# Moving the reciprocal square root of a group normalisation from GpSimd's power function to a Newton chain on VectorE

**Trace summary.** One profiled execution on the slowest core, in us unless ns is written; L12 is line 12 of the kernel. 1 busy time (PEld: TensorE's weight loads), 2 busy tenths in 40 slices (PEclk: granted clock), 3 DMA queues, 4 the chain that ended last, 5 costly groups with the idle time before them and its releaser, 6 DMA issues.

```text
span 2659.7 us, 38760 instructions
## 1 busy us (share of the span) xinstructions
PE 2556.3 (96%) x11424; PEld 1005.4 (38%) x11424; DVE 1981.6 (75%) x2624; ACT 1088.5 (41%) x1801; POOL 1157.4 (44%) x980
## 2 busy tenths in 40 slices
PE   5999999999999999999999999977999999999998
PEld 2333333333333333333333333322344444444443
DVE  5887787787787778777878868777558958958614
ACT  3455455455545545545554554443323132132100
POOL 4366466556556656655654664644103003003000
PEclk9999999999999999999999999988999999999999
DMA  5234153251423415324243340621353654733533
GB/s 154 71 81 115 61 131 85 59 134 59 114 81 95 115 45 136 88 66 119 61 117 90 95 106 20 169 96 29 128 206 138 240 186 141 279 137 140 190 114 156
DMA packets 209764, 308.97 MB, mean 116 GB/s; under 512 B 80273, under 2 KB 129553, under 8 KB 209553
## 3 DMA queue, kind: packets, MB, share of 16 engines
q1 hardware_dynamic: 209552, 306.36, 38.3%
HBM read 202.88 MB, written 52.69 MB: 96 GB/s over the span
## 4 chain that ended last, share of the span: by engine, by line
PE 87%; DVE 8%; issue 2%; ACT 1%; POOL 1%; DMA 1%; SPq 0%; DVEq 0%; ACTq 0%; POOLq 0%
PE bank L794 28%; PE bank L701 16%; PE bank L679 14%; PE bank L636 12%; PE bank L654 7%; PE bank L646 5%; DVE nmax L1206 3%; PE bank L668 2%; DVE prob_sum L1200 1%; ACT prob L877 1%; PE bank L695 1%; PE bank L662 1%; DVE tab_mem L1287 1%; DVE tab_mem L1286 0%; DVE val L1223 0%
## 5 line engine op out<-in xcount | busy, mean ns | idle before, releaser
L1206 DVE TENSOR_REDUCE nmax<-bank 128x1 f32<-128x512 f32 x1024 | 661.1, 683 | 253.2 <-PE bank L654 245.0
L877 ACT ACTIVATE prob<-bank 128x512 f32<-128x512 f32 x1024 | 556.1, 596 | 639.1 <-PE bank L679 633.0
L794 PE MATMUL bank<-v,u_slab 128*128 128x512 f16 x3456 | 746.9, 379 | 0.0
L1034 POOL TENSOR_TENSOR prob_sum<-prob_sum,prob 128x512 f32<-128x512 f32 x360 | 524.7, 1457 | 399.0 <-ACT prob L877 397.6
L701 PE MATMUL bank<-prob,val 128*64 128x512 f32 x2048 | 499.2, 605 | 0.0
L794 PEld LDWEIGHTS bank<-v,u_slab 128*128 128x128 f16 x3456 | 338.1, 98 | 407.0 <-issue 0.8
L654 PE MATMUL bank<-k_a,q_a 128*128 128x512 f16 x1024 | 387.4, 384 | 24.5 <-DVE nmax L1206 18.0
L1200 DVE TENSOR_TENSOR prob_sum<-prob_sum,prob 128x512 f32<-128x512 f32 x360 | 368.8, 1025 | 12.2 <-DVE shift L1216 8.9
L679 PE MATMUL bank<-q_a,k_a 128*128 128x512 f16 x1024 | 316.7, 383 | 13.7 <-ACT prob L877 12.0
L679 PE MATMUL bank<-q_b,k_b 128*128 128x512 f16 x1024 | 307.0, 382 | 0.9 <-DMA q_b<-shift 0.8
L701 PEld LDWEIGHTS bank<-prob,val 128*64 128x64 f32 x2048 | 132.8, 137 | 252.0 <-issue 218.5
(11 more groups left out here) (127 smaller groups left out, 2652.7 us busy)
## 6 DMA issues: line engine op xcount, KB each, us to landing
u_slab<-u_scratch SPq DMA_DIRECT2D x72, 1024.0 KB, 5.0
tile<-x_scratch SPq DMA_DIRECT2D x34, 1024.0 KB, 7.1
xs<-x SPq DMA_DIRECT2D x28, 1024.0 KB, 5.5
u_scratch<-u_w SPq DMA_DIRECT2D x96, 192.0 KB, 2.7
q_a<-qk_hi SPq DMA_DIRECT2D x64, 256.0 KB, 4.9
den_sb<-recip_scratch SPq DMA_DIRECT2D x128, 128.0 KB, 2.9
x_scratch<-xr SPq DMA_DIRECT2D x16, 1024.0 KB, 4.4
xr<-x SPq DMA_DIRECT2D x15, 1024.0 KB, 7.9
```

The source lines that it names most:

```text
L794: mm = pe.matmul(bank_at(pos, co)[:].rearrange("p (i n) -> p i n", i=2), slab[:, l, c, co * P:(co + 1) * P], image[v][:, 2 * c:2 * c + 2, ...
L877: act.activation(prob[:, (2 * u + e) % 8], sc_bank[bank_turn(s * 16 + 2 * u + e, 16 * HPI)[0]][:], ACT.Exp, scale=float(D) ** -0.5).then_i ...
L1034: nc.gpsimd.tensor_tensor(acc, in0, prob[:, (2 * kc + 1) % 8], ALU.add).then_inc(s1["sum1"], 1)
L1206: dve.tensor_reduce(nmax[:, m // 2, m % 2:m % 2 + 1], src[:], AX.X, ALU.max, negate=True)\
```

**Starting point.**

| | before |
|---|---|
| median of 3 runs | 2661.53 us (2660.56 to 2663.59) |
| profiled execution, its own time | 2661.53 us |
| its span | 2659.7 us |
| TensorE busy | 2556.3 us, 96% |
| VectorE busy | 1981.6 us, 75% |
| ScalarE busy | 1088.5 us, 41% |
| GpSimd busy | 1157.4 us, 44% |
| TensorE in 60 to 1700 us | busy 1610.37 of 1640 us |
| TensorE in 2000 to 2380 us, three windows | busy 380.00 of 380 us |
| first `root` on GpSimd | first operation starts at 14.41 us, the last (0.20 us) at 19.69 us |
| GpSimd ahead of it | two memsets, over at 7.95 us |
| `ve` for image 0 on VectorE | starts at 14.09 us, 0.16 us |

**Computes.**

```python
def _gn(v, G=32, eps=1e-5):
    B_, C_, H_, W_ = v.shape
    g = v.reshape(B_, G, C_ // G, H_, W_)
    m = jnp.mean(g, axis=(2, 3, 4), keepdims=True)
    s = jnp.var(g, axis=(2, 3, 4), keepdims=True)
    return ((g - m) / jnp.sqrt(s + eps)).reshape(v.shape)

x = x + attention(_gn(x), Wq, bq, Wk, bk, Wv, bv)      # 8 heads of 64
x = x + masked_conv3x3(_gn(x), weight, bias, mask_weight, filter)
```

**Patch.**

`root` and the constant tile `fixed` are removed. `finish` on VectorE now goes on itself: a shift and a multiply-add on the bits of `ve` give a first guess of the reciprocal square root, four Newton steps of three operations each refine it, and a last operation writes `nbias`. That is 15 operations on VectorE after `ve`, each behind a wait for the one before it, in place of eight on GpSimd; the semaphore's total goes from 8 steps after `ve` to 15. The call sites of `root` on GpSimd go, and so does GpSimd's wait between its memsets, so that its memsets follow one another.

```diff
-ROOT_STEPS = 8
+MAGIC = float(0x5F3759DF)
...
             def finish(src, release):
-                chain(dve.scalar_tensor_tensor(out=ve[:, 0:cols], in0=src[:, 0:cols], scalar=EPS, in1=gmv[:, 0:cols, 1],
+                v, t0, t1, rs = ve[:, 0:cols], nt[:, 0, 0:cols], nt[:, 1, 0:cols], rstd[:, 0:cols]
+                chain(dve.scalar_tensor_tensor(out=v, in0=src[:, 0:cols], scalar=EPS, in1=gmv[:, 0:cols, 1],
                                                op0=ALU.add, op1=ALU.add))
                 sync()
                 dve.sem_inc(release, 1)
-                step.n += ROOT_STEPS
+                chain(dve.tensor_scalar(t0.bitcast(I32), v.bitcast(I32), 1, None, ALU.logical_shift_right))
+                sync()
+                chain(dve.tensor_scalar(rs.bitcast(I32), t0.bitcast(I32), -1.0, MAGIC, ALU.mult, ALU.add))
+                for _ in range(4):
+                    sync()
+                    chain(dve.tensor_tensor(t0, rs, rs, ALU.mult))
+                    sync()
+                    chain(dve.scalar_tensor_tensor(out=t1, in0=t0, scalar=-0.5, in1=v,
+                                                   op0=ALU.mult, op1=ALU.mult))
+                    sync()
+                    chain(dve.scalar_tensor_tensor(out=rs, in0=t1, scalar=1.5, in1=rs,
+                                                   op0=ALU.add, op1=ALU.mult))
+                sync()
+                chain(dve.scalar_tensor_tensor(out=nbias[:, 0:cols], in0=gmv[:, 0:cols, 0], scalar=-1.0, in1=rs,
+                                               op0=ALU.mult, op1=ALU.mult))
...
-        def root(signal, start, cols):
...
-                    if s == 1 and u == 6 and more:
-                        root(s_stat, (img + 2) * STAT_STEPS, NC)
-                    if s == 3 and u == 5 and not more:
-                        root(s2["stat2_step"], S2_STEPS, K8)
...
                 nc.gpsimd.memset(k_b[half][D:P], 0.0).then_inc(s1["kb_clear"], 1)
                 nc.gpsimd.memset(q_b[half][D:P], 0.0).then_inc(s1["kb_clear"], 1)
-                if half == 0:
-                    pool.wait_ge(s1["kb_clear"], 2)
-                    for k, value in enumerate((-0.5, 1.5, -1.0)):
-                        nc.gpsimd.memset(fixed[:, k], value).then_inc(s1["fixed_set"], 1)
-                    pool.wait_ge(s1["fixed_set"], 3)
-                    root(s_stat, STAT_STEPS, NC)
-                    pool.wait_ge(s_stat, STAT_STEPS)
...
             for pair in range(1, PAIRS):
-                root(s2["stat2_step"], S2_STEPS * (pair + 1), K8)
                 for n in range(K8):
                     mask_tile(pair, n)
```

More of the change, by code:

```diff
@@ L159, in build @@
         mwf = sb(top, "mwf", [P, NC], F32)
-        fixed = sb(top, "fixed", [P, 3, K8], F32)
         ident = cst[:, C_ID:C_ID + P]
@@ L175, in build @@
             "w_loaded0", "w_loaded1", "w_hi_done", "w_split", "x_loaded", "x_first0", "x_first1", "x_first2",
-            "x_first3", "xr_loaded0", "xr_loaded1", "kb_clear", "fixed_set", "xn_ready", "xn_hi", "xn_split",
+            "x_first3", "xr_loaded0", "xr_loaded1", "kb_clear", "xn_ready", "xn_hi", "xn_split",
             "qk_ready", "qk_out", "qk_full", "qk_split", "qk_moved", "ring_full", "ring_free",
@@ L215, in statistics @@
+                sync()
+                chain(dve.scalar_tensor_tensor(out=nbias[:, 0:cols], in0=gmv[:, 0:cols, 0], scalar=-1.0, in1=rs,
+                                               op0=ALU.mult, op1=ALU.mult))
             return moments, aggregate, centre, finish
         def stat_steps(cols):
-            return 2 * cols, 3 * cols, 3 * cols + 3, 3 * cols + 3 + 1 + ROOT_STEPS
+            return 2 * cols, 3 * cols, 3 * cols + 3, 3 * cols + 3 + 3 + 12 + 1
         _, STAT_AGG, STAT_DEV, STAT_STEPS = stat_steps(NC)
```

**Effect.** Slower: a run takes 0.88% more time than it did.

The changed kernel takes 2684.28 us (2684.02 to 2689.76, 4 runs) against 2662.1 us (2660.56 to 2663.59, 4 runs): a ratio of 1.0088, with a 95% interval of 1.0074 to 1.0103. It is 22 us slower. The forecast was 2663.4 us, from 2657 to 2670 us.

The account below looks back on a forecast made before the run. The prediction took TensorE, 96% busy at full clock, as the bound. Start 0, attention +1.4, first pair +0.5 and later pairs 0 summed to +1.9 us, so 2663.4 us, range 2657 to 2670 us.

Parts of the forecast that it names:

- the chain should last 15 x 0.20 = 3.0 us: Square-root operations moved to VectorE: 15 dependent small operations starting 0.20 us apart should take 3.0 us in all.
- Images: Seven attention uses: VectorE stops 3 us at u = 6, costing TensorE 0.2 us each, +1.4 us in all.
- The rival: Slower: chain operations queue behind memsets and additions, 4 us at start, 1 us per image, 2673 us; any slower outcome 0.15.
- The start: Before TensorE's first projection: nbias 2.6 us earlier, but operations may wait for memsets; put at 0, from -2.6 to +4.
- The first pair: Convolution's first pair, ScalarE waiting for nbias: nbias about 0.7 us earlier, shift row delayed by 3 us, together +0.5 us.
- The second half of the term: First pair of the convolution: the shift row is delayed by 3 us, within a term of +0.5 us.
- The later pairs: Convolution pairs after the first: TensorE busy throughout, split_v moves by 3 us, the norm comes 1 us sooner; effect 0.

**Why the prediction was wrong.**

**The main cause.** The 15 small operations on VectorE, 3.1 us when GpSimd is quiet, took 7.9 us in each of the seven image places (the uses in the attention after the first) and 6.3 us at the first pair of the convolution, since GpSimd had five operations (three at the first pair) on SBUF, the engines' shared on-chip memory, in a row at that very time and each of them held up one operation of the chain: 0.8 to 1.3 us for an operation that otherwise takes 0.16 us. VectorE's row maxima, sums and splits stand behind the chain in its program, so they came up to 8 us late, and TensorE ran dry: in a window of 3 us behind each chain in the attention it was busy for 1.0 to 1.7 us, where in the kernel before, as far behind `ve`, it was busy for 2.5 to 3.0 us. The proof is that the same instructions on VectorE, with GpSimd only made to wait until they were over, gave 2662.28 us in place of 2684.28 us (ratio to the kernel before 1.0001, 0.9992 to 1.0011). The counterproof leaves GpSimd's operations as they are and keeps the running value in PSUM, the memory of TensorE's results, so that the chain reads at most one operand from SBUF: 3.0 us per chain beside the same GpSimd operations, and 2665.28 us. In these two kernels 3.6 and 3.8 us of the difference to 2684.28 us are a gain at the start; the seven image places, which lost 19.1 us in the changed kernel, lost 4.5 us with GpSimd waiting and 6.4 us with the chain through PSUM.

The Trainium skill, "SBUF — State Buffer", section "Who interferes with whom", says that a VectorE instruction with two SBUF inputs contends with a GpSimd instruction that reads SBUF, and one with at most one SBUF input, outside the two-port modes, does not. The traces agree: 1.19 us with two inputs from SBUF beside a GpSimd operation of 1.26 us, 0.16 us with one of them in PSUM beside one of 1.27 us.

**The step that failed: "the chain should last 15 x 0.20 = 3.0 us".** The 0.20 us came from two operations at 13 us, when GpSimd had nothing to do. The count and the step were right for a quiet GpSimd (3.1 us); the term was mis-sized by 4.8 us per image. The forecast did say that GpSimd's additions may stretch the chain, but its sum has only 0.2 us of TensorE's time per image for the whole stop. The trace of the kernel before had the better witness, the same two small operations in an image, and GpSimd beside them:
```profile
569.86 0.92 DVE L204 TENSOR_TENSOR dm<-mv,gmv 128x4 f32<-128x4 f32 x1 [0.15 <-DVE gmv L201]
570.81 0.83 DVE L206 TENSOR_TENSOR dm<-dm 128x4 f32<-128x4 f32 x1
```
```profile
569.23 1.53 POOL L1034 TENSOR_TENSOR prob_sum<-prob_sum,prob 128x512 f32<-128x512 f32 x1 [2.72 <-ACT prob L877]
570.71 0.91 POOL L1063 TENSOR_TENSOR u_w<-u_t,u_w 128x384 f16<-128x384 f32 x1
```
Each took 0.8 to 0.9 us instead of 0.16 and ended when the GpSimd operation beside it did; so it was in all seven images. The right estimate was 3 us plus about one GpSimd operation for each that GpSimd has in line during the chain. The same timeline shows that line around the old square root: a division ahead of it, and behind it a sum, a residual, a weight operation and a sum.

**Images: 0.2 us each was forecast, 2.7 us was measured.** The forecast set a stop of 3 us on VectorE against its 2.13 us of idle time before the next row maximum and a next unit without maxima. That slack is real and absorbs most of a chain of 3 us: with GpSimd waiting an image cost 0.6 us more than before, with the chain through PSUM 0.9 us, so even there 0.2 us was too little. It absorbs most of 6 us too: with two Newton steps instead of four, a chain of 6.1 us in the mean, an image cost 0.9 us. Beyond that TensorE pays for most of it: with 7.9 us of chain, 1.7 us more, the mean period of five images was 1.7 us longer. One of these five images, the one in which the clock also fell, lost 1.8 us more than the mean of the other six; without it the chain was 1.85 us longer and an image 1.4 us. That the bound lies at about 6 us is read from these few kernels, one profiled execution each, and not tested by itself.

**The rival was the right one, at half its price.** The forecast named chain operations that queue behind memsets and additions as the way to slower, at 2673 us and with a chance of 0.15 for any slower outcome: 4 us at the start, 1 us in each image and 0.5 us at the first pair. It was 0 at the start, 2.7 us in each image and 2.5 us at the first pair, so the queueing was named and its place was not.

**The start: right within its bounds.** The forecast put 0 there, from -2.6 to +4 us. An operation of the chain did wait for a memset, 3.49 us, and the first projection began 0.85 us late. When the statistics of the second image (image 1) came, even this was gone. The 2.6 us of gain that the forecast worked out for an undisturbed chain is what came out, to the tenth, when GpSimd waited between its memsets (the first projection at 25.37 us against 27.95); by the second image's statistics it had become 3.7 us.

**The first pair: wrong in sign for its first half.** `nbias` was to come 0.7 us earlier than GpSimd's; measured from `ve` it came 2.5 us later (6.3 us against 3.7), through three GpSimd operations in a row, and ScalarE, whose next exponentials stand behind the normalisation in its program, waited 7.06 us instead of 3.62. With the convolution's square roots alone on VectorE the first normalisation of the pair started 2.4 us later after its `ve`. Where the chain ran undisturbed, 3.1 us, the normalisation did start 0.6 to 0.7 us sooner after `ve` than before. What the chain cost TensorE at this one place is less sure than in the images: up to the second pair the changed kernel lost 2.5 us, but the chain through PSUM lost 3.1 us there though its `nbias` was early, and no run says why. The second half of the term, 0.5 us for a shift row that is 3 us late, was not measured by itself.

**The later pairs: right.** The chain took 3.1 us there, with no GpSimd operation beside it, TensorE was busy without a gap, and nothing was lost.

**What to carry to other kernels.**

The price of a short operation on VectorE is the price beside what GpSimd does at that moment: look up small operations with two SBUF operands in that very stretch of the trace, not in a quiet one, and count how many GpSimd operations stand in line, since a chain of dependent small operations paid for each of them almost in full here (five of 0.9 to 1.3 us made 3.1 us into 7.9 us). A chain that has to stand there should keep its running value in PSUM so that no operation reads two operands from SBUF, or GpSimd should be made to wait for it: the first was worth 19 us and the second 22 us here, of which nearly 4 us each were gained at the start, without any less work. Moving work from a less busy engine to a busier one (GpSimd 44%, VectorE 75% before) delays everything behind it in that engine's program. Here the slack took up most of a delay of 6 us, and most of what went beyond it reached TensorE.

**What the runs showed of the hardware.**

- A tiny operation can wait for nearly all of a large one: those of 128x4 elements took 0.84 to 1.23 us in the rows above and ended with the GpSimd operation beside them (1.23 and 1.26 us, 0.84 and 0.92 us). By then GpSimd's next operation had started and held up the chain's next one, so that each GpSimd operation cost the chain one wait. In the chain it was always VectorE's operation that was held up: GpSimd's 128x512 additions stayed at 1.26 to 1.28 us there.
- `rstd * rstd`, the same tensor as both inputs, took as long as two different ones (1.19 us against 1.20 us, 0.16 us when nothing was beside them).
- An integer multiply-add of 128x4 elements with one SBUF input and SBUF output took 3.49 us at the start (0.17 us with GpSimd quiet), beside a memset, which reads nothing, while float operations with two SBUF inputs right behind it took 0.16 us beside the next memset.
- With an operand in PSUM the step from one dependent operation to the next is still 0.19 to 0.20 us (0.19 from 575.59 to 575.78 us), and the whole chain took 3.0 us against 3.1 us with every operand in SBUF and GpSimd quiet, so the detour through PSUM cost nothing here.
